# The rounding tails of a gelu, both halves of the hidden rows on GpSimd

## The chip, the cores and the metric

One core of one Trainium2 chip runs the whole program. The metric is the device time of one execution in microseconds, the median over the runs. All times below are microseconds from the start of the profiled span unless marked otherwise.

## The reference

A transformer block on x of shape (8, 512, 256), in float32, with the attention and the feed-forward part side by side on the same normalised input:

```
xn  = layernorm(x)
att = softmax(rope(q) rope(k)^T / 4) v, 16 heads of 16, then Wo and bo
ffn = W_con . butterfly_down(gelu(butterfly_up(W_exp . xn + b_exp) + up_bias)) + b_con + down_bias
out = x + att + ffn
```

The hidden width of the feed-forward part is 1024. Each butterfly is ten stages of pairwise 2x2 mixing with weights of its own; both are linear, so the kernel folds them into the two projection matrices.

## The kernel before, in words

**Staging.** A front part loads the weights, folds the butterflies and prepares batch 0. Then come eight batches (number 0 to 7: the first, five in a hardware loop, one more, and the last), each of 32 steps. At every step TensorE makes scores in one layout for the row maxima (layout A, line 1031, eleven steps ahead), scores in the other layout for the exponentials (layout B, line 1043), the products with v (line 1052) and a dense task from the table DENSE: projections of q, k and v, the up projection (`up`, eight tasks, line 965), the down projection (`down`, four tasks, line 976) and others. In batch 0 the dense tasks `con` (line 988) and the vector work at line 816 finish the folding of the down weights, in steps 2 to 17.

**Precision.** A float32 operand x is split into a head (x rounded to the format that TensorE multiplies fast) and a tail (x minus its head), and three products stand for one. The hidden rows after the gelu are split so as well: `g_parts[:, 0]` holds the heads and `g_parts[:, 1]` the tails of 8 chunks of 128 hidden rows by 256 tokens. A batch has two halves of 256 tokens (`tp` 0 and 1), and so two rounds of gelu, heads and tails.

**One round.** ScalarE brings the `up` results from PSUM into `g_raw`, and after step 15 (`tp` 0) or 25 (`tp` 1) applies the gelu to it in two instructions, one for chunks 0 to 3 and one for 4 to 7 (line 549). VectorE makes the heads of both halves of the chunks after step 15 or 26 (`gelu_heads`, line 770, counted by the semaphore g_head). Then GpSimd makes the tails of chunks 0 to 3 (line 442, semaphore g_low), and VectorE those of chunks 4 to 7 after step 19 or 28 (`gelu_tails`, line 775, semaphore g_high). Both have 128 partitions of 1024 elements. A `down` task waits for g_low and g_high (lines 971 and 972); tasks 0 and 1 are at steps 24 and 26, tasks 2 and 3, which use the second half of the tokens, at steps 29 and 30. ScalarE waits for g_low or g_high before it overwrites the lower or upper chunks of `g_raw` with the next half (line 511).

**Order on the engines.** Each engine has one queue, and its order is written out by hand. On VectorE a step begins with two row maxima (line 694), then the evacuations of the step's dense tasks, then the turn of the attention outputs (lines 755, 759, 763) and, last, the heads and tails. The row maxima read PSUM banks of layout A; there are two such banks (RING_A = 2), so a score matmul at line 1031 waits for the maximum of the one two before it. On GpSimd the order of a batch is POOL_ORDER: `hidden0` and `hidden1` are the tails of the two halves, between `norm0` and `norm1` and behind `norm2` (normalisations of a head group, line 450). On TensorE the odd steps run layout B, layout A, the products with v and then the dense tasks.

Of the kernel before, what the change touches and what calls it, by code (L numbers as in the profile page):

```python
# [35 lines left out]
F32 = mybir.dt.float32  # L36
F32R = mybir.dt.float32r
ALU = mybir.AluOpType
# [9 lines left out]
HC = HID // P  # L48
# [26 lines left out]

PLACE = {
    "leave": 1, "invert": 2, "x_in": 25, "stats": 1, "norm": 4, "rope": (8, 12),
    "turn": (10, 14), "gelu": (15, 25), "heads": (15, 26), "tails": (19, 28), "out_turn": (20, 6), "store": 20, "x_again": 22
}
POOL_ORDER = ("norm3", "guess", "rope0", "rope1", "norm0", "hidden0", "norm1", "residual", "norm2", "hidden1")  # L80
PE_ORDER = (("B", "A", "D"), ("B", "A", "V", "D"))
# [24 lines left out]
def dense_at(s, first, last):  # L106

    return [task for task in DENSE.get(s, ()) if has(*task, first, last)]
# [25 lines left out]
def need(engine, semaphore, count):  # L134

    if isinstance(count, int) and count <= 0:
        return
    engine.wait_ge(semaphore, count)


def build(nc, x, w_nat_d, columns, w_path, w_exp_b, w_con_d, tables, rows_d, out):
    ctx = ExitStack()
    with ctx:
        def sb(name, shape, dt=F32):
            return ctx.enter_context(nc.sbuf_tensor(name, shape, dt))
# [46 lines left out]
        g_parts = sb("g_parts", [P, 2, HC, 2 * P], F32R)  # L192
# [9 lines left out]
        def cut(start, words):  # L202
            return arena[:, start:start + words]
# [10 lines left out]
        g_raw = cut(24 * KB, 8 * KB).rearrange("p (k t) -> p k t", k=HC)  # L214
# [34 lines left out]
        raw_up, gelu_done, g_head, g_low, g_high, base_done, result_ready, stored = map(  # L249
            sem, ("raw_up", "gelu_done", "g_head", "g_low", "g_high", "base_done", "result_ready", "stored"))  # L250
# [57 lines left out]
        def con_ops(s):  # L308

            return [op for op in outer_ops(1) if sum(CON[:s]) <= op[0] < sum(CON[:s + 1])]  # L310
# [79 lines left out]
        def _(pool):  # L390
# [48 lines left out]
            def tails(b, tp):  # L439

                need(pool, g_head, 2 * (2 * b + tp + 1))
                nc.gpsimd.tensor_tensor(g_parts[:, 1, :HC // 2, :], g_raw[:, :HC // 2, :],  # L442
                                        g_parts[:, 0, :HC // 2, :].bitcast(F32), ALU.subtract).then_inc(g_low, 1)

            def normalise(group, g):

# [184 lines left out]
        def _(dve):  # L631
            def norm_stats(front, between):
                need(dve, x_in_sem, 16 * (front + 1))
                n = LN_OPS * front
                for t in range(TB):
                    nc.vector.bn_stats(stats[:, t, :], x_in[:, t, :]).then_inc(ln_step, 1)
                need(dve, ln_step, n + 4)
                between()
                for t in range(TB):
                    nc.vector.bn_aggr(mean_var[:, t, :], stats[:, t, :]).then_inc(ln_step, 1)  # L640
                need(dve, ln_step, n + 8)
                nc.vector.tensor_scalar(ln_tmp[:, 0, :], mean_var[:, :, 1], EPS, None, ALU.add).then_inc(ln_step, 1)

            def norm_apply(front):

                n = LN_OPS * front
                need(dve, ln_guess, front + 1)
                nc.vector.tensor_tensor(ln_tmp[:, 3, :], ln_tmp[:, 2, :], ln_tmp[:, 2, :], ALU.mult).then_inc(ln_step, 1)
                need(dve, ln_step, n + 10)
                nc.vector.tensor_tensor(ln_tmp[:, 4, :], ln_tmp[:, 3, :], ln_tmp[:, 0, :], ALU.mult).then_inc(ln_step, 1)  # L650
                need(dve, ln_step, n + 11)
                nc.vector.tensor_scalar(ln_tmp[:, 3, :], ln_tmp[:, 4, :], -0.5, 1.5, ALU.mult, ALU.add).then_inc(ln_step, 1)
                need(dve, ln_step, n + 12)
                nc.vector.tensor_tensor(ln_tmp[:, 5, :], ln_tmp[:, 2, :], ln_tmp[:, 3, :], ALU.mult).then_inc(ln_step, 1)
                need(dve, ln_step, n + 13)
                for t in range(TB):
                    nc.vector.tensor_scalar(x_in[:, t, :], x_in[:, t, :], mean_var[:, t, 0:1], ln_tmp[:, 5, t:t + 1],  # L657
                                            ALU.subtract, ALU.mult).then_inc(ln_step, 1)
# [6 lines left out]
            def rope_products(front, t):  # L665

                need(dve, raw_ready, 4 * front + 2 * t + 2)
                if t == 0:
                    for g in range(GROUPS):
                        need(dve, stack_in[g], 16 * STACK_DMAS * front)  # L670
                nc.vector.tensor_tensor(qk_slot(t, AGAIN), qk_raw[:, :, :],  # L671
                                        cos_b[:, None, :].broadcast_to([P, 2, SEQ]),
                                        ALU.mult).then_inc(rope_dve, 1)
# [23 lines left out]
            def maxima_ahead(b, s):  # L697

                maxima(b + (s + LEAD) // STEPS, (s + LEAD) % STEPS)
# [51 lines left out]
            def turn_outputs(group):  # L751

                need(dve, pv_done, TB * (group + 1))
                need(dve, o_over, group)
                nc.vector.transpose(o_turned.rearrange("p b d -> p (b d)"), ps_o[:, :]).then_inc(o_evac, 1)

            def invert_sums(group):
                need(dve, o_evac, group + 1)
                nc.vector.reciprocal(o_inv[:, :], o_turned[:, :, HD]).then_inc(o_inverse, 1)  # L759

            def turn_back(chunk, c):
                need(dve, o_over, 2 * (chunk + 1))
                nc.vector.transpose(o_rows[:, c, :], o_scaled.rearrange("p b d -> p (b d)")).then_inc(o_back, 1)  # L763

            def gelu_heads(b, tp):

                for half in range(2):
                    ks = slice(HC // 2 * half, HC // 2 * (half + 1))
                    need(dve, gelu_done, 2 * (2 * b + tp) + half + 1)
                    nc.vector.tensor_copy(g_parts[:, 0, ks, :], g_raw[:, ks, :]).then_inc(g_head, 1)  # L770

            def gelu_tails(b, tp):

                need(dve, g_head, 2 * (2 * b + tp + 1))
                nc.vector.tensor_tensor(g_parts[:, 1, HC // 2:, :], g_raw[:, HC // 2:, :],
                                        g_parts[:, 0, HC // 2:, :].bitcast(F32), ALU.subtract).then_inc(g_high, 1)

            def batch(b, first, last):
                for s in range(STEPS):
                    if s == PLACE["stats"] and not last:  # L780
                        norm_stats(b + 1, lambda: maxima_ahead(b, s))
                    elif s + LEAD < STEPS or not last:
                        maxima_ahead(b, s)
                    if first:
                        con_sums(con_ops(s))
                    if s == PLACE["norm"] and not last:
                        norm_apply(b + 1)
                    for task in dense_at(s, first, last):
                        evacuate(b, first, last, task)

                    if s % SLOT == PLACE["leave"] and not (first and s < SLOT):
                        turn_outputs(GROUPS * b + s // SLOT - 1)
                    if s % SLOT == PLACE["invert"] and not (first and s < SLOT):
                        invert_sums(GROUPS * b + s // SLOT - 1)
                    if s == PLACE["out_turn"][1] and not first:
                        turn_back(2 * b - 1, 1)
                    if s == PLACE["out_turn"][0]:
                        turn_back(2 * b, 0)

                    for t in range(2):  # L800
                        if s == PLACE["rope"][t] and not last:
                            rope_products(b + 1, t)
                        if s == PLACE["turn"][t] and not last:
                            rope_turn(b + 1, t)
                    for tp in range(2):
                        if s == PLACE["heads"][tp]:
                            gelu_heads(b, tp)
                        if s == PLACE["tails"][tp]:
                            gelu_tails(b, tp)

            def con_sums(ops):

                for i, near, _, new, (weight, _), made, _ in ops:
                    need(dve, con_sum, made)
                    dve.wait_ge(con_mul, i + 1)
                    nc.vector.scalar_tensor_tensor(out=new, in0=near, scalar=weight, in1=con_tmp[:, i % 3, :],
                                                   op0=ALU.mult, op1=ALU.add).then_inc(con_sum, 1)
# [64 lines left out]
            with dve.Fori(1, BATCH - 2) as b:  # L882
                batch(b, False, False)
# [285 lines left out]
```

## Time and profile before

| | before |
|---|---|
| median of the runs, us | 765.3 (764.17 to 772.85, 3 runs) |
| the profiled execution: its time, us | 767.1 |
| the profiled execution: its span, us | 765.3 |
| mean granted TensorE clock of the span | 0.96 |

The span goes from the first to the last instruction in the trace, and the time of an execution is measured around it. Matmuls are pipelined, so a matmul's shown start and end overlap those of its neighbours a little. In a row of a timeline "x2" stands for two instructions in a row that the view has merged, with the time from the start of the first to the end of the last.

### The profile page before, as it was taken

Reading aid. Unit: us, or ns where it says so; the run is one execution under the profiler, and the core shown is the slowest. Engines: PE = TensorE matmul, PEld = TensorE weight load, DVE = VectorE, ACT = ScalarE, POOL = GpSimd, SP = SyncE. Lnnn points to the kernel's source line nnn. Section 1 sums busy time; section 2 is a strip of 40 time slices with the busy share of each in tenths; the row PEclk is TensorE's granted clock in tenths of the full one; section 3 lists DMA queues with packets and bytes.
Section 4 is the critical chain, followed back from the end, with each engine's and each line's share of the span. In section 5 each row is a group of like instructions: output and inputs, shape, how many; then the busy total and the mean of one; then the engine's idle time right before and its main releaser. Section 6 shows DMA issues by size and latency. Waiting matters only on the chain.

```text
span 765.3 us, 13342 instructions
## 1 busy us (share of the span) xinstructions
PE 700.8 (92%) x4240; PEld 424.5 (55%) x4240; DVE 570.0 (74%) x1044; ACT 451.3 (59%) x818; POOL 168.9 (22%) x115
## 2 busy tenths in 40 slices
PE   2478988999999999999999999999999999999996
PEld 2344544665566565565565555655565556645564
DVE  3878898678866988678876988688867887676622
ACT  1623777635755567736765576646773576556751
POOL 4021132111511033201511043102411152100220
PEclk9855998999999999999999999999999999999989
DMA  9330002410052103310150004310341004110100
GB/s 325 131 126 30 2 1 83 153 43 2 29 162 76 42 0 138 124 42 1 64 189 34 17 1 145 117 42 1 110 152 43 1 23 166 51 42 2 57 1 27
DMA packets 31331, 53.47 MB, mean 70 GB/s; under 512 B 2996, under 2 KB 16820, under 8 KB 30020
## 3 DMA queue, kind: packets, MB, share of 16 engines
q1 hardware_dynamic: 18864, 39.90, 14.8%
q10 hardware_dynamic: 12436, 13.17, 5.4%
q8 instruction: 17, 0.28, 0.2%
q14 instruction: 14, 0.11, 0.0%
HBM read 14.72 MB, written 4.19 MB: 25 GB/s over the span
## 4 chain that ended last, share of the span: by engine, by line
PE 67%; DVE 11%; ACT 10%; issue 8%; DMA 2%; SPq 1%; POOL 0%; DVEq 0%; ACTq 0%; POOLq 0%
PE banks L1052 13%; PE banks L965 11%; PE banks L1043 11%; PE banks L976 9%; PE banks L1031 9%; PE banks L939 7%; DVE row_max L694 5%; PE banks L954 4%; ACT arena L542 3%; ACT L542 2%; ACT arena L549 2%; ACT L549 2%; PE banks L932 1%; DVE x_in L657 1%; DMA w_nat<-w_nat_d 1%
## 5 line engine op out<-in xcount | busy, mean ns | idle before, releaser
L694 DVE TENSOR_REDUCE row_max<-banks 128x1 f32<-128x512 f32 x512 | 327.2, 680 | 63.2 <-PE banks L1031 61.7
L542 ACT ACTIVATE arena<-banks 128x512 f32<-128x512 f32 x512 | 274.2, 600 | 161.2 <-PE banks L1043 160.8
L1031 PE MATMUL banks<-stack 48*128 48x512 f32 x512 | 148.6, 446 | 24.9 <-DMA stack<-qk_parts 11.6
L1043 PE MATMUL banks<-stack 50*128 50x512 f32 x512 | 146.8, 501 | 16.3 <-ACT arena L542 14.9
L1052 PE MATMUL banks<-arena 128*32 128x512 f32 x1024 | 139.0, 615 | 0.2 <-ACT arena L542 0.2
L1043 PEld LDWEIGHTS banks<-stack 50*128 50x128 f32 x512 | 55.4, 186 | 103.5 <-ACT arena L542 68.1
L965 PEld LDWEIGHTS banks<-xT_now,w_up 128*128 128x128 f32 x768 | 95.1, 188 | 26.4 <-issue 20.3
L965 PE MATMUL banks<-xT_now,w_up 128*128 128x256 f32 x768 | 108.2, 290 | 0.0
L1031 PEld LDWEIGHTS banks<-stack 48*128 48x128 f32 x512 | 74.0, 192 | 57.6 <-DVE row_max L694 40.2
L976 PE MATMUL banks<-w_down,g_parts 128*128 128x256 f32 x768 | 101.3, 289 | 0.1
L976 PEld LDWEIGHTS banks<-w_down,g_parts 128*128 128x128 f32 x768 | 95.0, 193 | 9.4 <-issue 3.9
L516 ACT ACTIVATE arena<-banks,gelu_bias 128x256 f32<-128x256 f32 x128 | 53.7, 470 | 61.4 <-PE banks L965 61.3
L450 POOL TENSOR_TENSOR arena<-arena,o_inv 128x256 f32<-128x256 f32 x32 | 22.1, 691 | 275.0 <-DVE o_inv L759 275.0
L739 DVE TENSOR_TENSOR arena<-banks,arena 128x256 f32<-128x256 f32 x32 | 13.6, 424 | 73.0 <-PE banks L976 73.0
L427 POOL TENSOR_TENSOR qk_parts<-qk_raw,cos_sin 128x1024 f32<-128x1024 f32 x14 | 33.7, 2407 | 121.3 <-DVE qk_parts L671 121.3
L939 PE MATMUL banks<-xT,w_qkv 128*128 128x512 f32 x192 | 54.6, 424 | 1.5 <-DVE xT L662 1.5
L939 PEld LDWEIGHTS banks<-xT,w_qkv 128*128 128x128 f32 x192 | 35.7, 198 | 25.4 <-issue 13.5
L442 POOL TENSOR_TENSOR g_parts<-arena,g_parts 128x1024 fp32r<-128x1024 f32 x16 | 38.9, 2430 | 28.6 <-DVE g_parts L770 28.6
L1052 PEld LDWEIGHTS banks<-arena 128*32 128x32 f32 x1024 | 20.3, 108 | 41.6 <-issue 34.5
L431 POOL TENSOR_TENSOR qk_parts<-qk_parts 128x1024 f32<-128x1024 f32 x14 | 33.3, 2375 | 41.4 <-DVE qk_parts L686 41.4
L531 ACT ACTIVATE qk_raw<-banks,per_row 128x512 f32<-128x512 f32 x28 | 19.3, 688 | 30.5 <-PE banks L939 30.5
L997 PE MATMUL banks<-w_o,o_rows 128*128 128x256 f32 x128 | 33.4, 406 | 3.4 <-DVE o_rows L763 2.7
(85 smaller groups left out, 548.6 us busy)
## 6 DMA issues: line engine op xcount, KB each, us to landing
stack<-qk_parts SPq DMA_DIRECT2D x128, 192.0 KB
xT_now<-xT SPq DMA_DIRECT2D x8, 1024.0 KB, 8.2
arena<-x_d ACTq DMA_DIRECT2D x8, 512.0 KB, 3.5
out_d<-arena ACTq DMA_DIRECT2D x16, 256.0 KB, 2.8
x_in<-x_d ACTq DMA_DIRECT2D x7, 512.0 KB, 6.0
stack<-shift SPq DMA_DIRECT2D x128, 4.0 KB
fold_b<-w_exp_b_d SPq DMA_DIRECT2D x1, 1028.0 KB, 13.2
con_a<-w_con_d ACTq DMA_DIRECT2D x1, 1024.0 KB, 4.8
```

Source lines behind the costliest of these rows:

```text
L427: nc.gpsimd.tensor_tensor(qk_slot(t, TAIL), qk_raw[:, :, :], sin_b[:, None, :].broadcast_to([P, 2, SEQ]), ALU.mult).then_inc(rope_pool, 1)
L442: nc.gpsimd.tensor_tensor(g_parts[:, 1, :HC // 2, :], g_raw[:, :HC // 2, :], g_parts[:, 0, :HC // 2, :].bitcast(F32), ALU.subtract).then_i ...
L516: nc.scalar.activation(g_raw[:, k, :], ps_d[:, j * 2 * P:(j + 1) * 2 * P], ACT.Identity, bias=gelu_bias[:, k:k + 1]).then_inc(raw_up, 1)
L542: nc.scalar.activation(probs[:, kb % 2, 2 * pair + parity, :], ring_b[:, u % RING_B, :], ACT.Exp, scale=SCALE).then_inc(exp_done, 1)
L694: nc.vector.reduce_max(row_max[:, g % 2, parity, pair, qb:qb + 1], ring_a[:, u % RING_A, :], AX.X).then_inc(max_done, 1)
L939: mm = nc.tensor.matmul(ps_d[:, :], w_qkv[:, w, c, i * P:(i + 1) * P], xT[:, a, c, :], start=(c, w, a) == (0, 0, 0), stop=(c, w, a) == (EC ...
L965: mm = nc.tensor.matmul(ps_d[:, j * 2 * P:(j + 1) * 2 * P], w_up[:, w, c, k * P:(k + 1) * P], xT_now[:, a, c, tok], start=(c, w, a) == (0, ...
L976: mm = nc.tensor.matmul(ps_d[:, 0:EMB], g_parts[:, a, k, tok], w_down[:, w, k, :], start=(k, w, a) == (0, 0, 0), stop=(k, w, a) == (HC - 1 ...
L997: mm = nc.tensor.matmul(ps_d[:, t * EMB:(t + 1) * EMB], o_rows[:, c, tok], w_o[:, c, :], start=c == 0, stop=c == EC - 1)
L1031: nc.tensor.matmul(ring_a[:, u % RING_A, :], stack[r:r + PROD, g, 0, slot, qb * P:(qb + 1) * P], stack[r:r + PROD, g, 1, slot, :], start=T ...
L1043: nc.tensor.matmul(ring_b[:, u % RING_B, :], stack[r:r + STACK, g, 1, slot, kb * P:(kb + 1) * P], stack[r:r + STACK, g, 0, slot, :], start ...
L1052: mm = nc.tensor.matmul(ps_o[32 * i:32 * i + 2 * HD, :], v_ones[:, kb, head_of(g, i), :], probs[:, kb % 2, i, :], start=kb == 0, stop=kb = ...
```

## The change

In every round GpSimd makes the tails of chunks 0 to 3 and then, in a second instruction, those of chunks 4 to 7, and counts them on g_low and g_high. VectorE's `gelu_tails` and its two places (after steps 19 and 28) are taken out. The waits for g_low and g_high are as they were.

```diff
 PLACE = {
     "leave": 1, "invert": 2, "x_in": 25, "stats": 1, "norm": 4, "rope": (8, 12),
-    "turn": (10, 14), "gelu": (15, 25), "heads": (15, 26), "tails": (19, 28), "out_turn": (20, 6), "store": 20, "x_again": 22
+    "turn": (10, 14), "gelu": (15, 25), "heads": (15, 26), "out_turn": (20, 6), "store": 20, "x_again": 22
 }
@@ gpsimd
             def tails(b, tp):
 
                 need(pool, g_head, 2 * (2 * b + tp + 1))
-                nc.gpsimd.tensor_tensor(g_parts[:, 1, :HC // 2, :], g_raw[:, :HC // 2, :],
-                                        g_parts[:, 0, :HC // 2, :].bitcast(F32), ALU.subtract).then_inc(g_low, 1)
+                for half, done in enumerate((g_low, g_high)):
+                    ks = slice(HC // 2 * half, HC // 2 * (half + 1))
+                    nc.gpsimd.tensor_tensor(g_parts[:, 1, ks, :], g_raw[:, ks, :],
+                                            g_parts[:, 0, ks, :].bitcast(F32), ALU.subtract).then_inc(done, 1)
@@ vector
-            def gelu_tails(b, tp):
-
-                need(dve, g_head, 2 * (2 * b + tp + 1))
-                nc.vector.tensor_tensor(g_parts[:, 1, HC // 2:, :], g_raw[:, HC // 2:, :],
-                                        g_parts[:, 0, HC // 2:, :].bitcast(F32), ALU.subtract).then_inc(g_high, 1)
-
             def batch(b, first, last):
@@ vector, batch
                         if s == PLACE["heads"][tp]:
                             gelu_heads(b, tp)
-                        if s == PLACE["tails"][tp]:
-                            gelu_tails(b, tp)
```

## Rows read from the trace of the kernel before

**Rows 1.** The page, busy time: engine, busy us, share of the span, instructions.

```profile
PE 700.8 (92%) x4240; PEld 424.5 (55%) x4240; DVE 570.0 (74%) x1044; ACT 451.3 (59%) x818; POOL 168.9 (22%) x115
```

**Rows 2.** The page, the chain that ended last, share of the span by engine.

```profile
PE 67%; DVE 11%; ACT 10%; issue 8%; DMA 2%; SPq 1%; POOL 0%; DVEq 0%; ACTq 0%; POOLq 0%
```

**Rows 3.** Single lines: instructions, shortest/median/longest ns, first and last start, form.

```profile
L442 POOL TENSOR_TENSOR g_parts<-arena,g_parts x16: 2351/2366/3395, 118.6 to 737.3; 128x1024 fp32r<-128x1024 f32 x16
...
L775 DVE TENSOR_TENSOR g_parts<-arena,g_parts x16: 1212/1214/1225, 131.3 to 737.3; 128x1024 fp32r<-128x1024 f32 x16
...
L816 DVE SCALAR_TENSOR_TENSOR con_b<-con_a,per_row,con_tmp x16: 463/474/1605, 73.0 to 123.7; 128x256 f32<-128x256 f32 x16
```

**Rows 4.** Timeline of GpSimd, batches 3 and 6: start, duration, line, [idle before <-releaser].

```profile
377.01 2.37 POOL L442 TENSOR_TENSOR g_parts<-arena,g_parts 128x1024 fp32r<-128x1024 f32 x1 [1.33 <-DVE g_parts L770]
382.12 0.62 POOL L450 TENSOR_TENSOR arena<-arena,o_inv 128x256 f32<-128x256 f32 x1 [2.74 <-DVE o_inv L759]
...
405.60 2.37 POOL L442 TENSOR_TENSOR g_parts<-arena,g_parts 128x1024 fp32r<-128x1024 f32 x1 [0.63 <-DVE g_parts L770]
...
658.41 2.37 POOL L442 TENSOR_TENSOR g_parts<-arena,g_parts 128x1024 fp32r<-128x1024 f32 x1 [0.63 <-DVE g_parts L770]
```

**Rows 5.** Timeline of VectorE, batch 3, its two tails.

```profile
384.14 1.22 DVE L775 TENSOR_TENSOR g_parts<-arena,g_parts 128x1024 fp32r<-128x1024 f32 x1
...
408.19 1.21 DVE L775 TENSOR_TENSOR g_parts<-arena,g_parts 128x1024 fp32r<-128x1024 f32 x1
```

**Rows 6.** Timeline of TensorE, batch 3, and batch 6's third down projection (its first four matmuls).

```profile
386.70 0.51 PE L1031 MATMUL banks<-stack 48*128 48x512 f32 x2
...
388.68 0.40 PE L1031 MATMUL banks<-stack 48*128 48x512 f32 x2
...
409.78 3.11 PE L976 MATMUL banks<-w_down,g_parts 128*128 128x256 f32 x24
...
662.58 0.72 PE L976 MATMUL banks<-w_down,g_parts 128*128 128x256 f32 x4
```

**Rows 7.** Timelines of GpSimd and VectorE, batch 0; the last row is the pair of L816.

```profile
118.56 2.35 POOL L442 TENSOR_TENSOR g_parts<-arena,g_parts 128x1024 fp32r<-128x1024 f32 x1 [2.16 <-DVE g_parts L770]
...
119.93 1.27 DVE L816 SCALAR_TENSOR_TENSOR con_b<-con_a,per_row,con_tmp 128x256 f32<-128x256 f32 x1 [0.25 <-ACT con_tmp L586]
...
119.93 1.67 DVE L816 SCALAR_TENSOR_TENSOR con_b<-con_a,per_row,con_tmp 128x256 f32<-128x256 f32 x2 [0.25 <-ACT con_tmp L586]
```

**Rows 8.** The chain that ended last, batch 0: start, duration, what.

```profile
116.69 0.14 issue
...
122.39 1.87 PE banks L988 x4
...
125.52 0.70 DVE arena L755
...
131.37 1.13 DVE g_parts L775
```

**Rows 9.** Timelines of GpSimd and TensorE, batch 7, second half.

```profile
737.32 3.40 POOL L442 TENSOR_TENSOR g_parts<-arena,g_parts 128x1024 fp32r<-128x1024 f32 x1 [0.63 <-DVE g_parts L770]
...
740.59 1.94 PE L1052 MATMUL banks<-arena 128*32 128x512 f32 x8
742.45 4.32 PE L976 MATMUL banks<-w_down,g_parts 128*128 128x256 f32 x24
```

**Rows 10.** Stretches: length, busy us of PE, PEld, DVE, ACT, POOL, granted clock, DMA.

```profile
735.00:738.40 3.40, 1.92 (x13) 0.52 (x12) 3.27 (x5) 3.35 (x5) 2.02 (x2) 0.99 0.00 0
131.00:134.00 3.00, 1.88 (x15) 1.47 (x14) 3.00 (x5) 2.29 (x6) 0.00 (x0) 1.00 0.06 3
403.30:409.80 6.50, 5.41 (x31) 1.91 (x30) 6.16 (x10) 4.72 (x9) 3.21 (x2) 1.00 0.00 0
...
738.40:740.50 2.10, 1.84 (x8) 0.77 (x4) 0.10 (x1) 1.28 (x3) 2.10 (x1) 0.50 0.00 0
```

## The prediction

> **What bounds the kernel now.** I read the page first. TensorE is busy 92% of the span, VectorE 74%, GpSimd 22% [rows 1], and the chain of work that ended last runs through TensorE for 67%, VectorE 11%, ScalarE 10%, GpSimd 0% [rows 2]. So taking 19 us of busy time off VectorE (16 tails of 1.21 us [rows 3]) is no forecast by itself. What counts is where a tail stands between two TensorE instructions. I therefore went to the timelines of one batch, number 3 of 0 to 7 (batches 1 to 6 repeat each other: GpSimd's tail of the second half starts at 405.60 in batch 3 and at 658.41 in batch 6, 84.27 us a batch [rows 4]), and looked at the two places where a tail is made: after step 15 (first half of the tokens) and after step 26 (second half). Then I read the first and the last batch by themselves, since there the surroundings differ.
>
> **What the change moves.** Sixteen VectorE subtractions of 128x1024 go (1.21 us each). Sixteen GpSimd subtractions of the same size come, each queued right behind the one that GpSimd makes already (median 2.37 us, longest 3.40 [rows 3]). No transfer is issued or moved. Two waits change their meaning: ScalarE's wait for g_high before it overwrites the upper half of g_raw, and TensorE's wait for g_high ahead of the down projection. Behind the new GpSimd instruction the next one in its queue is the normalisation of a head group (first half) or, a batch later, of the last group (second half).
>
> **First half, batches 1 to 6.** GpSimd's tail starts at 377.01, so a second one would end at 377.01 + 2 x 2.37 = 381.75. The next GpSimd instruction started at 382.12 [rows 4], so the queue costs nothing, with 0.4 us to spare. The users of this tail (ScalarE's evacuation at step 22, TensorE's down projection at step 24) were content with VectorE's, which began only at 384.14 [rows 5]. What the change gives back is the place of VectorE's tail: it holds up the two row maxima behind it, and TensorE's scores of the next step, which need them, took 0.51 us for two matmuls at 386.70 where the pair after it, waiting for nothing, took 0.40 [rows 6]. So 0.10 us per batch is to be had, not 1.21, since the maxima had slack. Six batches: **-0.6 us**.
>
> **Second half, batches 0 to 6.** GpSimd's tail starts at 405.60 [rows 4], and VectorE's ran at 408.19 to 409.40 [rows 5] and so was out of the way when TensorE started the down projection (L976) at 409.78 [rows 6]. Now the upper tail starts only when the lower ends: 405.60 + 2 x 2.37 = 410.34. From a producer's end to the first matmul behind its wait the chain shows 0.14 us, where TensorE waited for L816 [rows 8]. So the down projection starts at 410.48 instead of 409.78: 0.70 us late. TensorE's queue is in order, so everything behind it (scores, the other down projection, the next batch) moves by as much, and I find no slack behind: the chain goes on through TensorE into the next batch. VectorE's removed tail has no other effect there: it comes after the maxima for which TensorE waited. From the lower tail's start to L976's it is 4.18 us in batch 3 and 4.17 in batch 6, the last of the seven [rows 4, 6]. Seven batches: **+4.9 us**. The price of the tail is bounded by 2.35 and 3.40 us [rows 3]; the longest was made while VectorE's own tail ran beside it, and that tail is gone, so I take the median.
>
> **First batch, first half.** Here VectorE also folds weights (L816, two inputs in SBUF), and the trace shows what GpSimd does to it: L816 takes 0.47 us as a rule [rows 3], but the one at 119.93, issued while the tail at 118.56 ran, took 1.27 and ended 0.29 us after that tail; the pair was through at 121.60 [rows 7]. The new second tail follows at 120.9, or up to 0.3 later if the waiting L816 goes first, and ends at 123.3 to 123.6. The second L816 would then end 0.29 behind it, at about 123.7: 2.1 us late. The weight product that needs it (L988) started at 122.39 and would start at 123.7 + 0.14 = 123.84, or 1.45 us late, and the chain runs from it to VectorE's turn of the outputs at 125.52 and on [rows 8]. Further down the same chain holds VectorE's tail itself, 1.13 us at 131.37 [rows 8], and that falls away. Net **+0.3 us**. The bounds: -1.1 if the second tail doesn't hold up L816, +1.9 if TensorE stays at half clock through a 12-matmul group (1.6 us) behind the wait. I take the middle because the same collision stands in the trace.
>
> The Trainium skill (SBUF — State Buffer, section SBUF: two separate sides) states that VectorE and GpSimd share one pair of SBUF ports as an exclusive lock: a VectorE operation with two SBUF inputs and a GpSimd operation that reads SBUF wait for each other for a whole instruction. The trace agrees at 119.93 (1.27 us against 0.47), and by that rule the first batch loses its 0.3 us where plain sharing would let it keep most of the 1.1 us; the sums would be 4.6 and about 3.2 us.
>
> **Last batch.** There are no maxima left at step 28, so VectorE's tail ran beside GpSimd's, which took 3.40 us from 737.32 [rows 9]. Alone, two tails end at 737.32 + 4.74 = 742.06, and TensorE may start at 742.20. It started the down projection at 742.45 [rows 9], held up by its own earlier work at half clock. So **0**, with 0.25 us to spare.
>
> **The sum.** -0.6 + 4.9 + 0.3 + 0 = +4.6 us on the profiled span of 765.3, so 769.9. The profiled execution as a whole took 767.1 and would take 771.7; the median of the runs shown is 765.3 and would become 769.9. That is 0.6%, far under the 2% (15.3 us) that a measurement of this kernel can tell from no change.
>
> **Rivals.**
> *The down projection isn't late.* If TensorE reaches it later than GpSimd's second tail ends (it would take tails of at most 2.0 us, or 0.7 us lost elsewhere before it, for instance in the exponentials behind the table load), only the gains stay: -0.6 and between -1.1 and +0.3, so 763.6 to 765.0. Against it: the gap is the same from batch to batch and the shortest tail was 2.35 us [rows 3]. Chance 0.12.
>
> *The tails stretch.* If every second tail of the second half meets VectorE work that blocks it, as the one of 3.40 us did, the wait is 1.73 us instead of 0.70, and the last batch loses 0.8 as well: -0.6 + 7 x 1.73 + 0.3 + 0.8 = +12.6, or 777.9. Against it: VectorE's work in those 2.4 us is maxima (L694) and the shift parts out of PSUM, and GpSimd's present tails run at 2.37 beside such maxima. Chance 0.07.
>
> *TensorE's clock falls (the slower side).* In the last batch the clock fell from 0.99 to 0.50, after 3.40 us in which TensorE was busy for 1.92 [rows 10]. What followed took 1.94 us (L1052) and 4.32 us (L976) [rows 9], where the latter is 3.11 at full clock [rows 6] and the former, by the same halving, about 1: some 2.2 us for one fall. The new stall stands behind a stretch that already has idle time, 5.41 us busy in 6.50, still at clock 1.00 [rows 10]. If the added 0.70 us tips it in every batch from 0 to 6, the price is 7 x 2.2 = 15.4, and 4.6 + 15.4 gives 785.3, slower by 2.6%. It decides from five batches on. Against it: from 131 to 134 in the first batch, TensorE was busy for 1.88 of 3.00 us and kept its clock [rows 10], a larger gap than the new one. Chance 0.08, all falls together 0.05. The Trainium skill (TensorE: Matmul & The Clock Gate, section What's actually happening) says that the throttled state is the default and that activity releases it; the last batch's fall to 0.50 after a half-idle stretch agrees.
>
> **How the numbers follow.** The forecast case (769.9, its own range 767 to 773 from the bounds of the first batch and a tenth of a us on each stall) has 0.71; the three rivals 0.12, 0.07 and 0.08; 0.02 is left for what I don't see. For eight in ten I take in most of the first rival below and part of the stretched tails above: 764.5 to 776. Faster by over 2% has no case that reaches it (0.02), slower by over 2% is the clock rival with five falls or more and what I don't see (0.06), and 0.92 is left for no change.
>
> **What would show it.** In the profile after: GpSimd's two tails back to back at 2.37 us each; TensorE's first matmul of the third down projection of batches 0 to 6 waiting 0.6 to 0.8 us for the upper one; a batch period of 84.9 us instead of 84.3; the pair of scores after step 20 at 0.40 us; in the first batch a second L816 at about 2.5 us and the tail's 1.13 us gone from the chain; the last batch with its down projection near 742.45 plus what came before. A period that stays at 84.3 or falls would refute the second-half step; granted clock under 1.00 behind the down projection would bring in the clock rival.

## The result, and the profile after

The changed kernel takes 775.2 us in the median of 18 executions (766.8 to 776.8), the kernel before 766.4 in as many: a ratio of 1.0085, interval 1.006 to 1.011. The forecast was 769.9, "no change by 2%". The direction and the class held, and the time lies inside the range of 764.5 to 776 near its upper end, but the loss is larger than the 4.6 us worked out: 8.9 us between the medians, 6.5 us by the ratio (4.6 to 8.4 over its interval), which lies close to that of the means (1.0087) and below that of the medians (1.0116). The forecast also stood on a median of 765.3 from three executions of the kernel before, 1.1 us under that of eighteen. The profiled execution has a span of 774.0 (before 765.3), so 8.7 us are to be found in two traces.

The page of the changed kernel, busy time and the chain by engine:

```profile
PE 708.1 (91%) x4240; PEld 428.9 (55%) x4240; DVE 556.1 (72%) x1028; ACT 451.5 (58%) x818; POOL 205.3 (27%) x131
...
PE 68%; DVE 10%; issue 8%; ACT 7%; POOL 4%; DMA 1%; SPq 1%; DVEq 0%; POOLq 0%; ACTq 0%
```

Sixteen subtractions went from VectorE to GpSimd (570.0 to 556.1 and 168.9 to 205.3 us busy), and GpSimd, 0% of the chain before [rows 2], now holds 4% of it. The single line of the tails and the waits that end at the down projection (L970):

```profile
L444 POOL TENSOR_TENSOR g_parts<-arena,g_parts x32: 2347/2369/2537, 119.4 to 748.2; 128x1024 fp32r<-128x1024 f32 x32
```

```profile
PE banks L970 <- POOL g_parts L444: 2.8, 7, 0.4
```

Seven waits, one in each batch from 0 to 6, as the forecast had it; each shows 0.4 us of idle time, where 0.6 to 0.8 were named, while the start itself is 0.65 us late, as follows. In batch 3 (timeline of GpSimd, then of TensorE, then the chain):

```profile
380.83 4.71 POOL L444 TENSOR_TENSOR g_parts<-arena,g_parts 128x1024 fp32r<-128x1024 f32 x2 [1.39 <-DVE g_parts L772]
385.95 0.62 POOL L452 TENSOR_TENSOR arena<-arena,o_inv 128x256 f32<-128x256 f32 x1 [0.41 <-DVE o_inv L761]
...
409.26 4.68 POOL L444 TENSOR_TENSOR g_parts<-arena,g_parts 128x1024 fp32r<-128x1024 f32 x2 [0.63 <-DVE g_parts L772]
```

```profile
390.47 0.41 PE L1025 MATMUL banks<-stack 48*128 48x512 f32 x2
...
414.09 3.10 PE L970 MATMUL banks<-w_down,g_parts 128*128 128x256 f32 x24 [0.39 <-POOL g_parts L444]
```

```profile
411.59 2.36 POOL g_parts L444
413.95 0.14 issue
414.09 3.10 PE banks L970 x24
```

From the lower tail's start to the down projection it is now 414.09 - 409.26 = 4.83 us, where it was 4.18 [rows 4, 6]. The queue of the first half still has 0.41 us to spare, and the scores after step 20 (L1025) take 0.41 us where they took 0.51 [rows 6].

Where the 8.7 us are. Each stretch is a difference of starts in the two chains; "first sums" is the pair of L816 (L810 after the change) that runs beside the tail, and "down" the first down projection of a batch:

| stretch | before | after | difference |
|---|---|---|---|
| span's start to the first sums (ahead of the change) | 119.93 | 120.78 | +0.85 |
| first sums to down of batch 0 | 21.86 | 23.16 | +1.30 |
| down of batch 0 to down of batch 6 | 505.69 | 508.62 | +2.93 |
| down of batch 6 to down of batch 7 | 79.59 | 83.05 | +3.46 |
| from there to the end | 38.21 | 38.39 | +0.18 |

The third line is the forecast's wait less its gain, in six periods of 84.77 us instead of 84.28. The second and the fourth are larger than worked out, and in both TensorE runs at half clock longer than before. In the first batch (timelines of VectorE and TensorE, then the stretch behind the pair after and before, the granted clock in the last column but two):

```profile
120.78 3.77 DVE L810 SCALAR_TENSOR_TENSOR con_b<-con_a,per_row,con_tmp 128x256 f32<-128x256 f32 x2 [0.25 <-ACT con_tmp L588]
```

```profile
124.70 2.04 PE L982 MATMUL banks<-con_b,mix_down 128*128 128x256 f32 x4 [1.45 <-DVE con_b L810]
...
127.82 2.74 PE L959 MATMUL banks<-xT_now,w_up 128*128 128x256 f32 x12
```

```profile
124.00:128.00 4.00, 3.30 (x9) 1.85 (x10) 3.73 (x7) 1.10 (x3) 0.27 (x1) 0.50 0.27 99
```

```profile
124.00:127.00 3.00, 3.00 (x20) 2.12 (x19) 2.27 (x5) 2.01 (x5) 0.00 (x0) 1.00 0.19 70
```

The pair of sums takes 3.77 us instead of 1.67 [rows 7], the weight product starts 3.92 us after the pair instead of 2.46, and the up projection behind it takes 2.74 us where the same twelve matmuls elsewhere take about 1.7. At the start of batch 7 (timeline of TensorE, then its granted clock, the last but two columns):

```profile
695.07 0.50 PE L1037 MATMUL banks<-stack 50*128 50x512 f32 x2 [1.03 <-DMA stack<-shift]
...
697.91 1.93 PE L1046 MATMUL banks<-arena 128*32 128x512 f32 x8
699.78 2.93 PE L959 MATMUL banks<-xT_now,w_up 128*128 128x256 f32 x12
```

```profile
690.00:696.00 6.00, 4.67 (x26) 1.80 (x22) 4.34 (x10) 2.96 (x7) 0.00 (x0) 1.00 0.01 3
...
696.80:703.60 6.80, 6.80 (x26) 3.95 (x26) 2.43 (x4) 1.73 (x5) 0.00 (x0) 0.50 0.01 2
```

The last batch has no projections of a next batch to fill its first steps, and TensorE waits there for ScalarE and for a transfer of shift rows. After a stretch in which it was busy for 4.67 of 6.00 us the clock fell to 0.50 for 6.8 us. The kernel before has the same wait there (L1043, 1.02 us) and kept its clock in the profiled execution, though the matching six microseconds of it (684.92 to 690.92) had TensorE busy for only 4.45 us.

### The profile page after: what moved, and what is told of

The parts are those of the page before. It is cut to its first block, busy times and chain, and to the rows that moved or that the text cites. A ratio compares the mean times of both kernels' runs of the same rounds, so it can differ in the third digit from the quotient of the medians.

```text
span 774.0 us, 13337 instructions
## 1 busy us (share of the span) xinstructions
PE 708.1 (91%) x4240; PEld 428.9 (55%) x4240; DVE 556.1 (72%) x1028; ACT 451.5 (58%) x818; POOL 205.3 (27%) x131
## 3 DMA queue, kind: packets, MB, share of 16 engines
HBM read 14.72 MB, written 4.19 MB: 24 GB/s over the span
## 4 chain that ended last, share of the span: by engine, by line
PE 68%; DVE 10%; issue 8%; ACT 7%; POOL 4%; DMA 1%; SPq 1%; DVEq 0%; POOLq 0%; ACTq 0%
PE banks L1046 12%; PE banks L970 12%; PE banks L959 12%; PE banks L1037 11%; PE banks L1025 8%; PE banks L933 7%; DVE row_max L696 4%; PE banks L948 4%; POOL g_parts L444 3%; ACT arena L544 2%; ACT arena L551 1%; ACT L544 1%; ACT L551 1%; PE banks L926 1%; DVE x_in L659 1%
## 5 line engine op out<-in xcount | busy, mean ns | idle before, releaser
L1025 PE MATMUL banks<-stack 48*128 48x512 f32 x512 | 148.1, 446 | 23.6 <-DMA stack<-qk_parts 11.6
L959 PEld LDWEIGHTS banks<-xT_now,w_up 128*128 128x128 f32 x768 | 97.3, 192 | 27.4 <-issue 21.3
L959 PE MATMUL banks<-xT_now,w_up 128*128 128x256 f32 x768 | 110.5, 294 | 0.0
L1025 PEld LDWEIGHTS banks<-stack 48*128 48x128 f32 x512 | 74.5, 194 | 55.4 <-DVE row_max L696 40.2
L970 PE MATMUL banks<-w_down,g_parts 128*128 128x256 f32 x768 | 101.8, 290 | 2.9 <-POOL g_parts L444 2.8
L970 PEld LDWEIGHTS banks<-w_down,g_parts 128*128 128x128 f32 x768 | 95.5, 194 | 13.4 <-issue 7.8
L444 POOL TENSOR_TENSOR g_parts<-arena,g_parts 128x1024 fp32r<-128x1024 f32 x32 | 75.3, 2375 | 28.6 <-DVE g_parts L772 28.6
L933 PE MATMUL banks<-xT,w_qkv 128*128 128x512 f32 x192 | 56.2, 434 | 1.5 <-DVE xT L664 1.5
L933 PEld LDWEIGHTS banks<-xT,w_qkv 128*128 128x128 f32 x192 | 36.6, 203 | 25.8 <-issue 13.5
L460 POOL TENSOR_TENSOR arena<-arena,per_col 128x1024 f32<-128x1024 f32 x8 | 19.2, 2396 | 65.2 <-DMA arena<-x_d 65.2
```

Of the source, the lines that this page charges most:

```text
L444: nc.gpsimd.tensor_tensor(g_parts[:, 1, ks, :], g_raw[:, ks, :], g_parts[:, 0, ks, :].bitcast(F32), ALU.subtract).then_inc(done, 1)
L933: mm = nc.tensor.matmul(ps_d[:, :], w_qkv[:, w, c, i * P:(i + 1) * P], xT[:, a, c, :], start=(c, w, a) == (0, 0, 0), stop=(c, w, a) == (EC ...
L959: mm = nc.tensor.matmul(ps_d[:, j * 2 * P:(j + 1) * 2 * P], w_up[:, w, c, k * P:(k + 1) * P], xT_now[:, a, c, tok], start=(c, w, a) == (0, ...
L970: mm = nc.tensor.matmul(ps_d[:, 0:EMB], g_parts[:, a, k, tok], w_down[:, w, k, :], start=(k, w, a) == (0, 0, 0), stop=(k, w, a) == (HC - 1 ...
L1025: nc.tensor.matmul(ring_a[:, u % RING_A, :], stack[r:r + PROD, g, 0, slot, qb * P:(qb + 1) * P], stack[r:r + PROD, g, 1, slot, :], start=T ...
```

## The experiments

Two questions were open: whether the terms of the forecast are right one by one, and whether the fall in the last batch belongs to the tails on GpSimd or to the place in time at which that batch starts. The numbers of all runs stand in one table below; each edit is shown against the changed kernel or the one before, as its expectation says. Where an edit calls `gelu_tails`, that function and its place in PLACE are as before the change.

**One half at a time.**

```diff
@@ gpsimd, tails (first halves alone; for second halves alone: not (tp == 1))
                 for half, done in enumerate((g_low, g_high)):
+                    if half == 1 and not (tp == 0):
+                        continue
@@ vector, batch (for second halves alone: tp == 0)
+                        if s == PLACE["tails"][tp] and tp == 1:
+                            gelu_tails(b, tp)
```

> The change made for the first half of the tokens alone; VectorE keeps its tail in the second half, after step 28. Theory A, the terms of the forecast: no wait at the third down projection, a batch period of 84.2 us (84.27 less the 0.10 of the scores), the pair of weight sums in the first batch at 3.8 us as in the changed kernel and about 1.3 us lost there; +0.7 us on the kernel before. Theory B, the clock: most of the 8.7 us of the changed kernel are TensorE at half clock that any shift of the program brings about; then this kernel also shows a fall at the start of the last batch and 770 us or more in most executions.

> The change made for the second half of the tokens alone; VectorE keeps its tail in the first half, after step 19. Theory A: a batch period of 84.9 us, the third down projection 0.6 us late in batches 0 to 6, the pair of weight sums in the first batch at 1.67 us as before; +3.5 to +4.5 us on the kernel before. Theory B: the same 0.6 us, but with a fall of the clock at the start of the last batch in most executions, +6.5 or more.

Theory A's terms came, one of them larger than named. The first halves alone lower the period by 0.15 us (84.13), lengthen the pair of sums to 3.76 and cost 1.75 us in the first batch, where about 1.3 were expected; the second halves alone raise the period by 0.62 us (84.91) and leave the first batch as it was. But both medians lie above theory A's (770.1 against 767, 773.4 against 770 to 771), and both profiles show the fall at the start of batch 7: 82.01 and 82.59 us from batch 6 to 7 where 79.6 and 80.2 were due.

**The wait in the middle.**

```diff
-                pe.wait_ge(g_high, 2 * b + i // 2 + 1)
                 for k in range(HC):
+                    if k == HC // 2:
+                        pe.wait_ge(g_high, 2 * b + i // 2 + 1)
```

> The changed kernel, but a down projection waits for the lower tails alone and for the upper ones only ahead of its thirteenth matmul, 1.5 us later. Theory A: the stall of 0.5 to 0.6 us is gone in all seven batches, the period is 84.2 us, and the time is 3.5 us or more below the changed kernel, about 771. Theory B: the period falls as well, but the long half clock in the first batch stays, and the fall at the start of the last batch comes and goes with the execution; spread of 767 to 773.

The stall is gone. The timelines of GpSimd and TensorE in batch 3 of this kernel:

```profile
405.80 4.70 POOL L444 TENSOR_TENSOR g_parts<-arena,g_parts 128x1024 fp32r<-128x1024 f32 x2 [0.63 <-DVE g_parts L772]
```

```profile
409.99 3.11 PE L971 MATMUL banks<-w_down,g_parts 128*128 128x256 f32 x24
```

TensorE starts 4.19 us after the lower tail's start, as before the change, while the upper tail still runs until 410.50, and doesn't stop in between. The period is 84.17. The median, 769.9, is 5.4 us under the changed kernel's from the earlier comparison. The period shows that the wait for GpSimd, and not the removal of work from VectorE or anything else about the tails, is the 0.6 us that each batch pays.

**The first batch as before.**

```diff
@@ gpsimd, tails
                 for half, done in enumerate((g_low, g_high)):
+                    if half == 1 and not (not (first and tp == 0)):
+                        continue
@@ vector, batch
+                        if s == PLACE["tails"][tp] and first and tp == 0:
+                            gelu_tails(b, tp)
```

> The changed kernel, but in the first half of the first batch VectorE makes the upper tail as before. Theory A: the pair of weight sums takes 1.67 us again, the first batch gets back 1.3 us, and the time is 774. Theory B: the half clock in the first batch is as short as before (6.8 us instead of 13.7) and the later falls are drawn anew: 771 to 775.

The pair takes 1.67 us again, the stretch behind it 21.93 (before 21.86), and the stretch at half clock is as short as before. The median fell to 770.6, by 4.7 us, which is more than the 1.3 of theory A. The profiled execution (767.3) has no fall in the last batch: 80.26 us from batch 6 to 7, and that is the old 79.59 and one stall. But this execution is the fastest of seven, 3.2 us under their median. So this run can't price the first batch by its median, and its trace doesn't show that most executions of this kernel escape the fall.

**A delay and nothing else.** Three kernels keep all tails as before the change and give TensorE more work once, in the first batch: one up projection's products made N times, with N = 2, 3 and 4.

```diff
-                    ffn_up(i, ps_d)
+                    ffn_up(i, ps_d, N if first and i == 7 else 1)
```

> The kernel before, with one up projection of the first batch made twice: 1.6 us more work for TensorE. Theory B, the place in time sets whether the clock falls: +1.6 us where no fall near 690 comes in, +4 to +4.6 where it does; with the two other delays the excess over the delay itself differs from one delay to the next. Theory C, the falls belong to the tails on GpSimd or come at random: +1.6 us, the same spread as the kernel before, and no excess at any delay; or the same excess at every delay.

> The kernel before, with one up projection of the first batch made three times: 3.3 us more work for TensorE. Theory B: +3.3 us or +5.7 to +6.3 us, by whether the fall near 690 comes in, and not the same excess as at the other delays. Theory C: +3.3 us, or the same excess as at 1.6 and 4.9 us.

> The kernel before, with one up projection of the first batch (the eighth) made four times over: about 4.9 us more work for TensorE and no other change. Theory B, the place in time alone decides whether the clock falls at the start of the last batch: the time rises by 4.9 us plus about 2.5 us wherever a fall near 690 to 700 comes in, so 773 to 774 in most executions. Theory C, the fall belongs to the tails on GpSimd: 771.3, the 4.9 us alone.

The expectations reckoned 1.6, 3.3 and 4.9 us of added work; in the traces the stretch that holds it grew by 1.3, 2.7 and 4.0 us. The medians rose by 6.5, 5.2 and 7.0 us against the kernel before in the same comparisons. All three profiles show the fall in the last batch, as here with N = 4 (timeline of TensorE):

```profile
692.32 0.63 PE L1044 MATMUL banks<-stack 50*128 50x512 f32 x2 [1.04 <-DMA stack<-shift]
...
695.47 1.93 PE L1053 MATMUL banks<-arena 128*32 128x512 f32 x8
697.34 2.59 PE L966 MATMUL banks<-xT_now,w_up 128*128 128x256 f32 x12
```

So the fall doesn't need an upper tail on GpSimd: work of a few us, put hundreds of us earlier, goes with it in all three traces. Theory C, that the fall belongs to these tails, falls. That the place in time decides is not shown either. No delay did without the fall, and from batch 6 to 7 the three traces lose about the same: 2.3, 2.8 and 2.4 us. The excess over the delay differs (5.1, 2.6 and 3.0 us by the medians), and for the largest of them the trace names another place: with N = 2 the clock also stays at half to the very end, and the stretch behind the first down projection of batch 7 takes 40.3 us where the two others and the kernel before take 38.2 to 38.4. The last 16 us of that trace, with the granted clock in the last column but two:

```profile
755.00:771.00 16.00, 9.30 (x32) 5.21 (x24) 3.07 (x5) 0.82 (x2) 0.62 (x1) 0.62 0.09 33
```

**Work for TensorE where it waits.** Six matmuls that nobody reads go into a PSUM bank that is free, twice.

```diff
+            def fill(b):
+                pe.wait_ge(raw_up, 2 * (HC * b + 1))
+                for c in range(EC):
+                    for w, a in SPLIT:
+                        nc.tensor.matmul(ps_dense[0][:, 0:2 * P], w_up[:, w, c, 0:P], xT_now[:, a, c, 0:2 * P],
+                                         start=(c, w, a) == (0, 0, 0), stop=(c, w, a) == (EC - 1, 1, 0))
                 for s in range(STEPS):
+                    if last and s in (7, 8):
+                        fill(b)
```

> The changed kernel with twelve idle matmuls (products that nobody reads, about 1.7 us) for TensorE in the last batch, six each before steps 7 and 8, where it waits for a transfer of shift rows. Theory B, the fall of the clock at the start of the last batch costs 2.5 to 3 us and comes from TensorE's idle time there: no half clock near 690 to 700, and the time falls by about 2 us in spite of the added work, to 772 to 773. Theory C, the fall is no cause but goes along with something else that is late there: time as before or up to 1.7 us more, 775 to 777.

> The kernel before with the twelve idle matmuls in the last batch. Theory B: no fall near 690 in any execution, but the kernel before seldom has one, so the time is 0.5 to 1.0 us above the kernel before (what of the added work the wait for the transfer doesn't cover) and the spread up to 774 narrows. Theory C: the same spread, 0.5 to 1.7 us higher.

In the changed kernel this failed: 774.6 us, and the profile still has a fall, a shorter one (granted clock 0.91 over 685 to 705 instead of 0.83). TensorE's waits further on, for the exponentials, were not filled, and a fall came behind them at 695. The 1.25 us saved from batch 6 to 7 are lost again behind it: the end takes 41.5 us instead of 38.4, at half clock for its last 13.5 us. The kernel before with the same filling has no fall in its profile and takes 766.5, within its interval the same as without. So the filling is no cure, and which waits bring the clock down isn't settled by it.

**Both mends, without and with the filling.**

The edits are those shown above, put together: the wait in the middle and the first batch as before, and then the filling as well.

> The changed kernel with both mends: VectorE makes the upper tail of the first half in the first batch, and a down projection waits for the upper tails only ahead of its thirteenth matmul. Theory A, the terms: no stall and no loss in the first batch, the period is 84.15 us, 0.8 us below the kernel before over six batches, so 765.6 plus the last batch's fall where it comes (768 then). Theory B gives the same numbers and the fall in a part of the executions.

> Both mends and the idle matmuls in the last batch. Theory B: no fall there in any execution, so a narrow spread, near 766.0 to 766.5 (765.6 and what of the 1.7 us of added work isn't covered by the wait for the transfer, about 0.7). Theory C: the spread of 765 to 770 stays, 0.7 us higher.

The periods are 84.16 and 84.13 us, 0.12 to 0.16 under the kernel before, and from the first down projection of batch 0 to that of batch 6 they are 0.7 and 0.8 us faster, so the tails on GpSimd do pay a little once nobody waits for them. Against the kernel before that is no measurable gain: ratios of 0.9992 (0.996 to 1.0024) and 0.9988 (0.9957 to 1.002). The first of the two also shows that a long half clock in the first batch comes without the collision too: its pair of sums took 1.67 us and its clock over 112 to 135 was 0.70 all the same, at a price of 1.54 us. (This trace is of the slowest of the twelve executions, 773.3; it also has a short fall in the last batch and a long one at the end.)

**The changed kernel once more.**

> The changed kernel once more, for a second trace. Theory B, the fall at the start of the last batch makes the difference between the executions near 772 and those near 776: a time up to 772.5 has no half clock between 685 and 700 and 80.2 us from the first down projection of batch 6 to that of batch 7; a time from 774.5 has the fall and 82.5 to 83.1 us there. The batch period is 84.75 us in either. Theory C, the spread comes from the front part before batch 0: the first weight sums of the tail's step (near 120 us) begin 3 us earlier or later, and the stretch from batch 6 to 7 is 83 us in both.

It took 768.7 us, with a span of 766.9, and there is no fall at the start of the last batch (timeline of TensorE, then the chain's down projections of batches 6 and 7, then the stretch before the place where the clock fell in the first trace):

```profile
692.42 0.50 PE L1037 MATMUL banks<-stack 50*128 50x512 f32 x2 [1.02 <-DMA stack<-shift]
...
694.96 1.06 PE L1046 MATMUL banks<-arena 128*32 128x512 f32 x8
695.96 1.70 PE L959 MATMUL banks<-xT_now,w_up 128*128 128x256 f32 x12
```

```profile
649.93 3.07 PE banks L970 x24
...
730.14 3.07 PE banks L970 x24
```

```profile
687.37:693.37 6.00, 4.67 (x26) 1.80 (x22) 4.34 (x10) 2.94 (x6) 0.00 (x0) 1.00 0.01 3
```

The same program, the same wait of about 1.02 us for the transfer, the same 4.67 us busy in six, and the batch goes through in 80.21 us instead of 83.05, as theory B said of an execution under 772.5. The period is 84.79 and 84.77. But the two spans differ by 7.1 us, and the 2.8 of the last batch are only part of that: the front part began its first sums 2.0 us earlier, the first batch took 0.8 us less, and the end took 36.8 us instead of 38.4, with the clock at 1.00 in its last 16 us. Theory C's source of spread, the front part, is real too.

| kernel | median (runs) | ratio, interval | period, us | sums to down, batch 0 | batch 6 to 7 | then to the end | clock 112-135 | clock 685-705 |
|---|---|---|---|---|---|---|---|---|
| before | 766.4 (18) | 1 | 84.28 | 21.86 | 79.59 | 38.2 | 0.85 | 1.00 |
| changed | 775.2 (18) | 1.0085, 1.006-1.011 | 84.77 | 23.16 | 83.05 | 38.4 | 0.70 | 0.83 |
| changed again | 768.7 (1) |  | 84.79 | 22.36 | 80.21 | 36.8 | 0.78 | 1.00 |
| first halves | 770.1 (12) | 1.0037, 1.0012-1.0062 | 84.13 | 23.61 | 82.01 | 38.1 | 0.70 | 0.83 |
| second halves | 773.4 (6) | 1.0090, 1.0074-1.0105 | 84.91 | 21.86 | 82.59 | 38.2 | 0.85 | 0.83 |
| wait in the middle | 769.9 (12) | 1.0041, 1.0021-1.0061 | 84.17 | 23.64 | 81.93 | 38.1 | 0.70 | 0.83 |
| first batch as before | 770.6 (7) | 1.0059, 1.0038-1.0080 | 84.75 | 21.93 | 80.26 | 38.1 | 0.85 | 1.00 |
| before, +1.3 us | 772.4 (7) | 1.0060, 1.0035-1.0085 | 84.29 | 23.19 | 81.84 | 40.3 | 0.85 | 0.83 |
| before, +2.7 us | 771.2 (8) | 1.0063, 1.0040-1.0085 | 84.27 | 24.51 | 82.37 | 38.4 | 0.85 | 0.83 |
| before, +4.0 us | 773.3 (12) | 1.0077, 1.0046-1.0108 | 84.27 | 25.89 | 81.97 | 38.3 | 0.85 | 0.83 |
| changed, filled | 774.6 (12) | 1.0078, 1.0043-1.0113 | 84.78 | 23.58 | 81.80 | 41.5 | 0.70 | 0.91 |
| before, filled | 766.5 (12) | 1.0009, 0.9988-1.0029 | 84.27 | 21.98 | 79.58 | 38.3 | 0.85 | 1.00 |
| both mends | 767.5 (12) | 0.9992, 0.9960-1.0024 | 84.16 | 23.40 | 81.11 | 40.3 | 0.70 | 0.91 |
| both mends, filled | 765.8 (12) | 0.9988, 0.9957-1.0020 | 84.13 | 21.76 | 79.65 | 38.4 | 0.85 | 1.00 |

The last six columns are of the profiled execution; the three delayed kernels are named by what their "sums to down" grew, which contains the added work; a period is a fifth of the way from the first down projection of batch 1 to that of batch 6.

## Why the forecast was right, and where it fell short

The time lies in the range partly by luck. The forecast case alone ended at 773; the range went up to 776 for tails that stretch, and they did not (two take 4.68 us). What filled that part of the range was the clock, at a place where the forecast looked for nothing.

- **First half, batches 1 to 6: held.** -0.10 us a batch was worked out, -0.15 measured where this half was changed alone. The 1.21 us of VectorE's tail are indeed hidden, but for this.
- **Second half, batches 0 to 6: held, a little large.** 0.70 us a batch were worked out; the second halves alone cost 0.62 and the wait in the middle takes it away. The start of L970 is 0.65 us later than before, counted from the lower tail; GpSimd's two tails take 4.68 us back to back where 4.74 were assumed.
- **First batch, first half: the mechanism held, the size missed.** The pair of sums (3.77 us, worked out as 3.8) and the weight product (1.46 us late, worked out as 1.45) came as reckoned. The Trainium skill (SBUF — State Buffer, section SBUF: two separate sides) has VectorE and GpSimd wait for each other over one lock, and the 3.77 us agree with it. The whole term was booked at +0.3 on the assumption that the clock would be back for the up projection behind it. It was not: 2.74 us instead of 1.7 bring the stretch to +1.30, within the bounds from -1.1 to +1.9. The size is the clock's: the five traces with the collision cost 0.50 to 1.78 us there, at a clock of 0.78 to 0.70, and of the nine without it eight keep 0.85 and one (both mends) has 0.70 and loses 1.54. So the long half clock goes with the collision, but that the collision alone brings it is not shown.
- **Last batch: the step that failed.** The forecast put 0 there, since the second half's tails still end in time, and that part is true, though with nothing to spare in the first trace: down projections 0 and 2 are 15.2 us apart (before 15.5), and the second of them starts 0.16 us after the tails end at 750.54. In the second trace 1.07 us lie between. The forecast did not look at the batch's first steps. There the profiled execution lost 2.8 us (83.05 - 79.59 less one stall of 0.62) to a fall of the clock.
- **The clock rival was placed wrongly.** It looked for falls behind the new stalls; there the clock stayed at 1.00 in all seven batches of the changed kernel's trace. The fall came at the start of the last batch, and it is not the change's own: a delay without any upper tail on GpSimd shows it too. Measured, and with the first batch and the last each split into the forecast's term and the clock's, the stretches are 0.25 + 1.05 + 2.93 + 0.62 + 2.84 = 7.7 us; the rest of the 8.7 are 0.85 ahead of the change and 0.18 at the end.

The execution without the fall bears out the terms: 0.50 in the first batch, 3.08 in the six periods and 0.62 in the next, 4.2 us where 4.6 were worked out. Its span is only 1.6 us above that of the kernel before, since its front part and its end were faster. That most of the 18 executions contain the fall is what their times and mean clocks suggest: 13 of them are over 773 us at 0.948 to 0.956, four near 772 at 0.958, and one took 766.8 at 0.964, the mean clock of the second trace. Only one of the 18 was traced, and a mean does not say where the clock fell.

What stays open: why the kernel before mostly escapes the fall while the delayed ones, by their times, mostly don't, and which of the short waits in the last batch's first steps bring it. That any other program would fall as well is not the answer: the kernel before with the filling is a different program too, takes 766.5 us, and its trace has no fall there.

## What to carry to other kernels

Moving work from a busy engine to an idle one is priced at the consumer: here a tail of 1.21 us off VectorE in the first half bought 0.15 us a batch, and in the second half one that let its consumer start 0.65 us later cost 0.62. Where a consumer reads its input in order, split its wait, so that it starts on the part that is ready; that took the whole stall away. And where TensorE has a stretch with many small waits, a difference of 2 to 3 us can come from the clock alone, and went here with a delay of 1.3 to 4.0 us hundreds of us earlier; so a difference of that size needs the granted clock of each stretch beside it, the front part and the end too, before it is put down to the edit.

## What was not expected of the hardware

- TensorE's clock fell from 2.4 to 1.2 GHz after a stretch in which it was busy for 4.67 of 6.00 us and its longest single wait was about 1 us, and in another execution of the same program, with the same waits and the same 4.67 us, it did not. The Trainium skill (TensorE: Matmul & The Clock Gate, section What's actually happening) says that how busy the array has recently been sets its clock; the first trace agrees, falling behind a stretch with idle time; but two executions alike in busy time and waits went different ways.
- GpSimd instructions and a waiting VectorE instruction took turns: with two tails queued on GpSimd, the first L810 came through between them and the second waited for the second tail, as the row of the chain shows, 2.58 us for an operation of 0.47:

```profile
121.98 2.58 DVE con_b L810
```
